# The first layer's output projection made transposed in a two-layer cross-attention kernel

## The diff under test

The output projection of layer 0 takes the weights as the stationary operand, so that y comes with features on partitions. The residual is read from the transposed copy of x. ScalarE writes the squares of the four feature chunks into the residual's buffer, GpSimd adds the four chunks in three adds, and four matmuls with a column of ones sum over the partitions, which gives the sum of squares per token. One power on GpSimd takes the place of four, and four transposes of the broadcast column spread the factor over the partitions. VectorE then writes the normalised x2 straight into XT. ScalarE's two copies per transposed block become one per chunk. The order of the units on all engines is new as well, and the loads of x and of the residual sit elsewhere in SyncE's order.

```diff
-            def project_out(a, s, k):
...
-                ins = split_chunk(bank[:, :], lambda p, c: AO[:, p, c, s * P:(s + 1) * P],
-                             lambda q, c: WO[:, q, c, :], k, C)
+                ins = split_chunk(bank[:, :], lambda p, c: WO[:, p, c, m * P:(m + 1) * P], lambda q, c: AO[:, q, c, :], k, C)
...
-            def x2_transpose(b_, s):
-                bank = free_b(b_, f"x2t{s}")
...
-                    keep_busy(bank, 4)
-                pe.wait_ge(dve_b, DVE_B.upto(b_, f"x2_{s}"))
-                for c in range(C):
-                    ins = pe.transpose(bank[:, c * P:(c + 1) * P], ybuf[:, s, c * P:(c + 1) * P], ident[:, :])
+            def square_sums(b_):
+                bank = free_b(b_, "ss")
...
+                    keep_busy(bank, 12)
+                pe.wait_ge(pool_a, POOL_A.upto(b_, "sa3"))
+                for s in range(SUB):
+                    ins = pe.matmul(bank[:, s:s + 1], xres[:, 0, s * P:(s + 1) * P], one[:, 0:1], start=True, stop=True)
+                ins.then_inc(pe_b, 1)
+
+            def y_spread(b_):
+                bank = free_b(b_, "rb")
...
+                    keep_busy(bank, 6)
+                pe.wait_ge(pool_b, POOL_B.upto(b_, "ry"))
+                for s in range(SUB):
+                    ins = pe.transpose(bank[:, s * P:(s + 1) * P], ry[:, s:s + 1].to_broadcast([P, P]), ident[:, :])
...
             def query1(b_, k):
...
-                if k == 0:
-                    pe.wait_ge(dve_b, DVE_B.upto(b_, "x2l3"))
+                pe.wait_ge(dve_b, DVE_B.upto(b_, f"x2l{k}"))
...
+            def add_squares(a, n):
+                into, other = ((0, 1), (2, 3), (0, 2))[n]
+                pool.wait_ge(act_a, ACT_A.upto(a, f"sqy{max(other, 1)}"))
+                if n == 2:
+                    pool.wait_ge(pool_a, POOL_A.upto(a, "sa2"))
+                pool.tensor_tensor(xres[:, into, :], xres[:, into, :], xres[:, other, :], ALU.add).then_inc(pool_a, 1)
...
-            def x2_evac(b_, s):
...
-                src = ring_b[bank_b(f"x2t{s}")][:, :].rearrange("p (c q) -> p c q", c=C)
-                act.activation(XT[:, :, s * P:(s + 1) * P], src, ACT.Copy).then_inc(act_b, 1)
-                act.activation(XS[:, 0, :, s * P:(s + 1) * P], src, ACT.Copy).then_inc(act_b, 1)
+            def x2_hi(b_, m):
...
+                act.activation(XS[:, 0, m, :], XT[:, m, :], ACT.Copy).then_inc(act_b, 1)
...
-                dve.scalar_tensor_tensor(ybuf[:, s, :], ybuf[:, s, :], ry[:, s:s + 1], gout_b[:, :], ALU.mult,
+            def x2_norm(b_, m):
+                if m == 0:
+                    dve.wait_ge(pe_b, PE_B.upto(b_, "rb"))
+                dve.scalar_tensor_tensor(XT[:, m, :], ybuf[:, m, :], gout_c[:, m:m + 1], ring_b[bank_b("rb")][:, :], ALU.mult,
```

More of the change, by code:

```diff
@@ L528, in step @@
                 if b_ is not None:
-                    for n in range(3):
+                    stack1(b_, 0)
+                if f is not None:
+                    load_x(f)
+                if a is not None:
+                    next_residual(a)
+                if b_ is not None:
+                    for n in range(1, 3):
                         stack1(b_, n)
-                    stack_max1(b_)
-                    next_image1(b_)
                 if f is not None:
-                    keep_x(f)
-                    load_x(f)
                     load_xt(f)
@@ L543, in step @@
                     next_blocks0(f)
+                if b_ is not None:
+                    next_image1(b_)
+                    store(b_, 0)
+                if f is not None:
                     stack_max0(f)
                 if b_ is not None:
-                    for n in range(4):
+                    store(b_, 1)
+                if a is not None:
+                    next_values0(a)
+                if b_ is not None:
+                    for n in range(2, 4):
                         store(b_, n)
@@ L665, in step @@
                 if b_ is not None:
-                    for n in range(2, 4):
-                        norm_y(b_, n)
+                    norm_y(b_)
                 if f is not None:
@@ L673, in step @@
                         o_lo(a, n)
+                    add_squares(a, 0)
                 if b_ is not None:
-                    for n in range(4):
+                    for n in range(3):
                         add_b2(b_, n)
+                if a is not None:
+                    add_squares(a, 1)
+                if b_ is not None:
+                    add_b2(b_, 3)
+                if a is not None:
+                    add_squares(a, 2)
             step(0, None, None)
@@ L825, in step @@
                         exps(a, 0, n)
+                    exps(a, 1, 0)
                 if b_ is not None:
+                    x2_hi(b_, 0)
+                if a is not None:
+                    exps(a, 1, 1)
+                if b_ is not None:
+                    x2_hi(b_, 1)
+                if f is not None:
                     for n in range(2):
-                        x2_evac(b_, n)
+                        x_hi(f, n)
                 if a is not None:
-                    for n in range(3):
+                    for n in range(2, 4):
                         exps(a, 1, n)
@@ L870, in step @@
                 if a is not None:
-                    o_hi(a, 1)
+                    for n in range(2):
+                        o_hi(a, n)
                 if b_ is not None:
                     exps1(b_, 1, 4)
-                if a is not None:
-                    o_hi(a, 2)
-                if b_ is not None:
                     for n in range(4):
@@ L891, in step @@
                 if b_ is not None:
+                    o1_hi(b_)
+                    for n in range(4):
+                        x_split(b_, n)
                     for n in range(4):
@@ L894, in step @@
                 if a is not None:
-                    y_sq(a, 1)
+                    for n in range(2):
+                        y_sq(a, n)
                 if f is not None:
@@ L1180, in step @@
                 if b_ is not None:
+                    for n in range(2):
+                        x2_norm(b_, n)
+                if f is not None:
+                    x_normed(f, 1)
+                if b_ is not None:
                     x2_lo(b_, 0)
-                    mean_y(b_, 3)
-                    norm_y(b_, 2)
+                    x2_norm(b_, 2)
                     x2_lo(b_, 1)
-                    norm_y(b_, 3)
+                    x2_norm(b_, 3)
+                if f is not None:
+                    x_normed(f, 2)
+                if b_ is not None:
                     for n in range(2, 4):
                         x2_lo(b_, n)
-                if f is not None:
-                    x_normed(f, 1)
                 if a is not None:
@@ L1192, in step @@
                 if f is not None:
-                    for n in range(2, 4):
-                        x_normed(f, n)
+                    x_normed(f, 3)
                 if b_ is not None:
                     q1_lo(b_)
[L1197 to L1202, removed]
+                    for n in range(5):
                         maxima1(b_, n)
@@ L1206, in step @@
                 if b_ is not None:
-                    for n in range(9, 14):
+                    for n in range(5, 8):
                         maxima1(b_, n)
@@ L1211, in step @@
                 if b_ is not None:
-                    maxima1(b_, 14)
+                    for n in range(8, 10):
+                        maxima1(b_, n)
+                if a is not None:
+                    o_evac(a, 1)
                 if f is not None:
@@ L1215, in step @@
                 if b_ is not None:
-                    maxima1(b_, 15)
+                    for n in range(10, 12):
+                        maxima1(b_, n)
+                if f is not None:
+                    maxima(f, 1)
+                if b_ is not None:
+                    for n in range(12, 16):
+                        maxima1(b_, n)
                 if a is not None:
@@ L1219, in step @@
                 if f is not None:
-                    for n in range(1, 7):
+                    for n in range(2, 5):
                         maxima(f, n)
@@ L1264, in step @@
                         residual_x(b_, n)
-                if a is not None:
-                    residual_y(a, 2)
                 if f is not None:
-                    for n in range(13, 15):
-                        maxima(f, n)
+                    maxima(f, 20)
                 if b_ is not None:
@@ L1310, in step @@
                     for n in range(1, 4):
+                        hidden(b_, n)
+                if f is not None:
+                    for n in range(28, 32):
+                        maxima(f, n)
+                if a is not None:
+                    residual_y(a, 2)
+                if b_ is not None:
+                    for n in range(2):
+                        residual_out(b_, n)
+                if a is not None:
```

(97 more changed lines are left out.)

336 lines of the change are left out of this document (135 added, 201 removed).

## The computation

```python
# layer 0: x (4, 2048, 512), ctx (4, 154, 512), 16 heads of 32
q_norm = rmsnorm(query, g_q); c_norm = rmsnorm(context, g_c)
Q, K, V = q_norm @ Wq, c_norm @ Wk, c_norm @ Wv        # split into heads
out = softmax(Q K^T * scale) @ V                       # heads merged again
x2 = rmsnorm(query + out @ Wo, g_out)                  # y * rsqrt(mean(y*y) + eps) * g_out
# layer 1: queries x2, keys and values from ctx, 8 heads of 16
ctx1 = softmax((x2 @ W_q)(ctx @ W_k)^T / 4) @ (ctx @ W_v)
X = x2 + ctx1 @ W_o
result = relu(X @ w1.T + b1) @ w2.T + b2 + X
```

## Where the time went without the edit

| what | value |
|---|---|
| median of 3 runs | 1494.88 us |
| the profiled execution's own time | 1495.35 us |
| its span | 1493.6 us |
| TensorE busy | 1416.5 us (95%), 8048 instructions |
| VectorE busy | 1024.1 us (69%) |
| ScalarE busy | 656.0 us (44%) |
| GpSimd busy | 302.7 us (20%) |
| chain that ended last, shares | PE 74%, DVE 12%, issue 6%, ACT 5% |
| 480 to 570 us: PE, DVE, ACT, POOL busy | 88.48, 67.08, 42.01, 19.94 us of 90 |
| mean granted TensorE clock | 0.987 |

### One profiled run, no edit

One profiled execution on the slowest core, in us unless ns is written; L12 is line 12 of the kernel. 1 busy time (PEld: TensorE's weight loads), 2 busy tenths in 40 slices (PEclk: granted clock), 3 DMA queues, 4 the chain that ended last, 5 costly groups with the idle time before them and its releaser, 6 DMA issues.

```text
span 1493.6 us, 26005 instructions
## 1 busy us (share of the span) xinstructions
PE 1416.5 (95%) x8048; PEld 569.7 (38%) x8048; DVE 1024.1 (69%) x1961; ACT 656.0 (44%) x1301; POOL 302.7 (20%) x303
## 2 busy tenths in 40 slices
PE   5789899999999999999999999999999999998988
PEld 4332334343343434343343434343443434342333
DVE  6735477786868676786868676776868676775644
ACT  4433443536354543536354543526354544525322
POOL 5002121222221121222222121212222121210201
PEclk9998899999999999999999999999999999999999
DMA  9760405041150505041240505041240505031000
GB/s 304 162 182 1 127 12 149 19 116 55 58 127 17 155 11 154 12 125 45 74 112 16 155 11 155 11 128 42 88 101 14 154 11 155 11 70 40 8 32 29
DMA packets 95106, 121.22 MB, mean 81 GB/s; under 512 B 18528, under 2 KB 55904, under 8 KB 95072
## 3 DMA queue, kind: packets, MB, share of 16 engines
q1 hardware_dynamic: 93200, 119.07, 28.4%
q10 hardware_dynamic: 1872, 1.72, 0.4%
HBM read 66.67 MB, written 22.22 MB: 60 GB/s over the span
## 4 chain that ended last, share of the span: by engine, by line
PE 74%; DVE 12%; issue 6%; ACT 5%; DMA 1%; SPq 1%; ACTq 0%; DVEq 0%; POOL 0%
PE pair L1447 42%; PE pair L1545 5%; PE pair L1601 4%; PE pair L1585 3%; PE pair L1589 3%; PE pair L1571 3%; PE pair L1641 2%; DVE XH L1152 2%; PE pair L1676 2%; PE pair L1680 2%; DVE mx L1050 2%; ACT Pr L759 1%; PE pair L1660 1%; PE pair L1460 1%; PE pair L1620 1%
## 5 line engine op out<-in xcount | busy, mean ns | idle before, releaser
L1447 PE MATMUL pair<-XH,W 128*128 128x512 f16 x1536 | 360.1, 379 | 2.2 <-DVE XH L1152 1.6
L1050 DVE TENSOR_REDUCE mx<-pair 128x2 f32<-128x308 f32 x512 | 227.2, 470 | 109.9 <-PE pair L1545 109.2
L1447 PEld LDWEIGHTS pair<-XH,W 128*128 128x128 f16 x1536 | 148.6, 98 | 161.5 <-DVE XH L1158 3.7
L1447 PE MATMUL pair<-AT,WQ 128*128 128x512 f16 x768 | 192.8, 379 | 1.0 <-DVE WQ L985 0.7
L1447 PE MATMUL pair<-WO,AO 128*128 128x512 f16 x768 | 187.2, 381 | 3.5 <-POOL AO L648 3.4
L751 ACT ACTIVATE Pr<-pair 128x512 f32<-128x512 f32 x256 | 143.6, 604 | 69.8 <-PE pair L1571 68.0
L648 POOL TENSOR_TENSOR AO<-ybuf,AO 128x512 f16<-128x512 f32 x64 | 87.0, 1370 | 336.1 <-ACT AO L765 336.1
L1115 DVE TENSOR_REDUCE mx<-pair 128x2 f32<-128x308 f32 x256 | 116.0, 476 | 51.7 <-PE pair L1641 50.8
L1545 PE MATMUL pair<-img,Qs 128*128 128x308 f16 x512 | 126.8, 298 | 8.0 <-DVE mx L1050 5.8
L652 POOL TENSOR_TENSOR ry<-msy,mhalf 128x1 f32<-128x1 f32 x64 | 42.4, 672 | 417.3 <-DVE msy L1091 417.3
L798 ACT ACTIVATE Pr<-pair 128x512 f32<-128x512 f32 x160 | 88.6, 595 | 74.6 <-PE pair L1665 66.5
(11 more groups left out here) (173 smaller groups left out, 1973.3 us busy)
## 6 DMA issues: line engine op xcount, KB each, us to landing
Qst<-Qs SPq DMA_DIRECT2D x192, 128.0 KB, 10.0
xin<-x SPq DMA_DIRECT2D x16, 1024.0 KB, 8.0
xt_in<-xt SPq DMA_DIRECT2D x16, 1024.0 KB, 10.5
xres<-x SPq DMA_DIRECT2D x16, 1024.0 KB, 5.3
out<-outb SPq DMA_DIRECT2D x64, 256.0 KB, 2.0
Q1st<-Q1s SPq DMA_DIRECT2D x192, 32.0 KB, 1.8
img<-stacks_d SPq DMA_DIRECT2D x12, 154.0 KB, 9.9
values_d<-Pr ACTq DMA_DIRECT2D x1, 1344.0 KB, 5.4
```

The source lines that it names most:

```text
L1050: dve.tensor_reduce(mx[:, s, 4 * m + 2 * half:4 * m + 2 * half + 2], ring_f[bank_f(f"m{n}")][:, 0:UNIT].rearrange("p (h k) -> p h k", h=2) ...
L1447: ins = pe.matmul(dst, lhs(p, c), rhs(q, c), start=c == 0 and n == 0, stop=c == chunks - 1 and n == len(PASSES) - 1)
```

## Expected

TensorE, busy for 95% of the span, was taken to bound the kernel. From 1494.9 us, 14 us of queue and 3 us of ScalarE waits came off and 3 us of new waits were added: 1481 us, range 1470 to 1493.

## Timing with the edit

Change in run time: +0.41%.

| | before | after |
|---|---|---|
| median, 20 runs each | 1492.71 us | 1499.53 us |
| ratio, with 95% interval | | 1.0041 (1.0028 to 1.0055) |
| the profiled execution's own time | 1495.35 us | 1500.87 us |
| its span | 1493.6 us | 1499.1 us |
| TensorE busy, instructions | 1416.5 us, 8048 | 1426.4 us, 7986 |

The account below looks back on a forecast made before the run.

Parts of the forecast that it names:

- net 7 to 14 us less queue: TensorE's queue over the kernel: 28.8 us of transposes removed, 7.2 us of spreading and 7 to 14 us of sums added.
- The four blocks of transposes: TensorE, each tile: four groups of four x2 transposes removed, 0.45 us each, 1.8 us a tile, 28.8 us in all.
- The spread: TensorE, each tile: four added spreading transposes, 0.45 us, 7.2 us in all.
- The sums: TensorE, each tile: four f32 matmuls with ones, eight short instructions, 0.45 to 0.9 us, 7 to 14 us in all.
- the lower bound: The 0.45 us a tile for the matmuls with ones, taken because they move one column; the queue term is then 14 us.
- a wait or two for ScalarE shrink: First stage of a tile: ScalarE loses four PSUM copies of 0.6 us, so waits may shrink, 2 to 4 us.
- the strongest way to a slower result: New serial chain doesn't fit: TensorE stands still 1.6 us a tile, 25.6 us against 14 saved, about 1506 us; slower 0.08.
- the 3 us set aside: Small TensorE waits for the square sums and before the second layer's query, 0.2 us a tile, +3 in the sum.

## Looking back

### Why the prediction was wrong

The forecast was 1481 us, 0.9% faster, and the kernel became 0.4% slower.

The step that failed is one that the forecast did not take: it added up TensorE's instructions and waits and gave the clock no term. The clock is the main cause. The four matmuls that sum the squares move one column each and take eight instructions, 0.98 us of every step. Behind them, next to a wait of 0.49 us for ScalarE, the granted clock fell from 2.4 to 1.2 GHz in 8 of the 13 loop steps, which then took 84.2 to 84.6 us where the others took 83.4 to 83.6 us; and near the end 27.3 us ran at 1.2 GHz, where the kernel before had none. With 128 columns of ones in place of one, all else and both waits the same, the clock stayed up in all 13 steps, and the ratio to the kernel before was 0.993 instead of 1.004. With, besides, sixteen filler matmuls near the end, 3.5 us of added work, it was 0.992 and the clock stayed up there as well. The same four matmuls put into the kernel before, which but for the first microsecond runs its 13 steps at 2.4 GHz, brought the clock down in each of its 13 steps and made the ratio 1.015.

In the Trainium skill, the page "TensorE: Matmul & The Clock Gate", section "HAM oscillation — how this bites in real kernels", tells of a clock that falls again and again because TensorE waits for data. The traces here agree that it falls and rises within a kernel, but waits alone did not do it: the kernel before has a wait of 0.49 us and one of 0.22 us for ScalarE at the start of a step and keeps 2.4 GHz there, and only the narrow matmuls made the difference in the loop.

The forecast also put "net 7 to 14 us less queue" into its sum with 14 us, 0.9 us a step, and this term was mis-sized. The four blocks of transposes did leave, 1.9 us a step (0.45, 0.44, 0.43 and 0.59 us from the start of each to the next instruction). The spread cost 0.44 us as forecast. The sums were put at 0.45 to 0.9 us, and the sum of the forecast took the lower bound because they move one column; they took 0.98 us. That leaves 0.5 us a step, and undisturbed steps show 83.65 - 83.46 = 0.19 us. Waits are not where the rest went, as TensorE's idle time in the 13 steps hardly changed (19.6 and 19.9 us). A part went to the row-maximum products of the first stage, before and then after:

```profile
L1545 PE MATMUL pair<-img,Qs 128*128 128x308 f16 x512 | 126.8, 298 | 8.0 <-DVE mx L1050 5.8
...
L1553 PE MATMUL pair<-img,Qs 128*128 128x308 f16 x512 | 135.2, 297 | 2.0 <-DVE Qs L1053 1.5
```

They are busy for 8.4 us more (8.2 us more in the kernel with one matmul of sums, whose clock stayed up in the loop) and have 6.0 us less idle time before them, net 2.4 us or 0.15 us a step. What took the remainder, and why these products became slower, is open.

What the lower bound rested on failed outright: that one column makes an f32 matmul cheap. Eight instructions with 1 column took 0.98 us and with 128 columns 1.09 us, so their price hangs on something other than the columns. The weight loads point to what it is: 128 of them keep the load side of TensorE busy for 15.6 us, 0.122 us each, with one column and with 128, and 0.98 / 8 = 0.122 us is the pace of the instructions. With one matmul in place of the four, which leaves out the sums of three quarters of the tokens, the step fell to 82.73 us and the ratio to 0.9855: with the sums at 0.25 us and the clock up in the loop, it is below the forecast.

The Trainium skill, page "TensorE: Matmul & The Clock Gate", section "LDWEIGHTS (loading the stationary operand)", puts a weight load at its columns divided by 1.2 GHz, which for 128 columns is an estimate of 107 ns by that page. The pace of 122 ns in the trace is near that; the single f32 load is recorded with 191 ns, and the loads overlap.

The forecast had a wait or two for ScalarE shrink, 2 to 4 us in all. At the start of a step they did: from 0.49 and 0.22 us to one of 0.49 us, 2.6 us over the loop. But a new wait for ScalarE, before the products of layer 1 that use its exponentials, costs 5.9 us there, so the costliest waits for ScalarE come to 11.8 us in place of 8.4 us.

The forecast named as the strongest way to a slower result that the new serial chain (squares, adds, sums, power, spread) doesn't fit, 1.6 us a tile. It fitted. The sums waited for GpSimd 0.21 us a step, 3.1 us in all, and the products with the split chunks of the normalised x2 waited 4.0 us in all. Together that is 7.1 us, more than twice the 3 us set aside, but the 3.7 us of waits before the transposes went, which the forecast did not count. The slower result came by another way than the one named.

What the forecast did not look at is the start and the end. The start became 9.3 us shorter (the first of the 13 steps begins at 170.9 us instead of 180.3 us); this goes with the new order and not with the sums, since with the sums put into the old order it began at 182.1 us. A part of it is the clock again, this time in favour of the change: 36.5 us of the start ran at 1.2 GHz before and 23.9 us after, worth up to (36.5 - 23.9) / 2 = 6.3 us. Which units of the order bring it was not isolated. The end became 10.1 us longer. With 128 columns of ones it was 5.8 us shorter again (229.8 against 235.6 us), and with, besides, one filler matmul before each of the 16 row maxima in the last step but one it was 226.4 us, close to the 225.5 us before, with the clock up throughout. So the end's loss is the clock as well, in part from the narrow sums and in part from the row maxima, which the new order puts back to back where the first stage's work is missing.

The account of the profiled executions then is: -9.3 us at the start; in the 13 steps -2.9 us (1087.8 us before against 13 x 83.455 = 1084.9 us undisturbed) and +7.6 us for the clock (up to 1092.6 us); +10.1 us at the end; together +5.5 us.

That the kernel with 128 columns and the filler, at a ratio of 0.992, comes near the forecast of 0.991 does not bear the forecast out. Of its 11.7 us of shorter span 10.2 us lie in the start, which the forecast did not look at, and 2.3 us in the 13 steps, where most of the 14 us should have been.

### What to carry to other kernels

When TensorE is the bound, price a change in two currencies: the time of its instructions, and what they do to its clock. Instructions that move hardly any columns, beside a wait that was harmless until then, can cost twice; give them more columns where these are nearly free, as here, or use fewer such instructions, and compare the granted clock in narrow windows before and after. Cut the span at a matmul that recurs: steps that alternate between two lengths tell of the clock at once, and a start and an end that moved against each other are seen that no average over the span shows.

### What the runs showed of the hardware

Columns were almost free in short f32 matmuls: eight instructions with 128x128 f32 weights took 0.98 us with one moving column and 1.09 us with 128.

Added work paid in two places: two f16 matmuls of 512 columns in each step brought the ratio from 1.0041 (1.0028 to 1.0055) to 0.9986 (0.9966 to 1.0007), and sixteen near the end made the end of the profiled execution 3.4 us shorter.

The fall of the clock did not hit each step of one program alike: 8 of 13 loop steps with the change, 3 of 13 with the filler, 13 of 13 with the sums in the old order, 10 of 13 with the sums moved. The kernel with the change also scattered more, 1492.8 to 1504.9 us over 20 runs, where the kernel before stayed within 1491.0 to 1496.0 us in 19 of its 20. With the sums moved, the one step that ran 10.2 us at 1.2 GHz took 87.85 us where the undisturbed took 84.0 us.
